# Attention with operand pieces built one batch ahead, and layer-norm statistics of six batches on ScalarE

**Profile.** How to read it: one execution, slowest core, us unless ns; L and a number is a source line. 1 busy time by engine, 2 the same in 40 slices (tenths; PEclk the granted TensorE clock), 3 DMA queues, 4 the chain that set the end, 5 groups by cost and what they waited for, 6 DMA issues and landing times.

```text
span 273.7 us, 8792 instructions
## 1 busy us (share of the span) xinstructions
PE 241.3 (88%) x2772; PEld 174.5 (64%) x2776; DVE 226.6 (83%) x751; ACT 157.1 (57%) x303; POOL 129.6 (47%) x228
## 2 busy tenths in 40 slices
PE   8497988888899889989696889999999999999994
PEld 3244555555555555645454537888979897989892
DVE  4668899899999899999978789979797887979642
ACT  1133766676676677758676636465555465646552
POOL 1736436552653545354756712535453444445351
PEclk9889999999999999999869999999999999999999
DMA  7990000000000000000000000000000000000000
GB/s 218 269 225 2 5 2 4 2 1 2 0 0 0 0 0 0 0 0 0 2 0 4 2 0 1 4 1 19 2 22 0 19 0 19 0 19 19 0 22 19
DMA packets 12562, 6.20 MB, mean 23 GB/s; under 512 B 4521, under 2 KB 12284, under 8 KB 12540
## 3 DMA queue, kind: packets, MB, share of 16 engines
q1 hardware_dynamic: 12246, 5.48, 8.2%
q10 hardware_dynamic: 294, 0.44, 0.5%
HBM read 4.87 MB, written 1.05 MB: 22 GB/s over the span
## 4 chain that ended last, share of the span: by engine, by line
DVE 49%; PE 25%; issue 15%; POOL 3%; DVEq 3%; ACT 2%; DMA 1%; POOLq 0%; SPq 0%; ACTq 0%
DVE negmax L552 12%; DVE negmax L559 4%; PE bank_av L1272 4%; DVE q2T L548 3%; DVE u L879 3%; DVE qcat L774 2%; PE bank_t L1043 2%; DVE choice L714 2%; PE bank_av L1155 2%; DVE qcat L763 2%; PE bank_t L1250 2%; DVE choice L726 2%; PE bank_t L1069 2%; PE bank_s L1030 1%; DMA cs<-ctx_in 1%
## 5 line engine op out<-in xcount | busy, mean ns | idle before, releaser
L914 ACT ACTIVATE prob<-bank_st 128x768 f32<-128x768 f32 x64 | 52.4, 818 | 42.1 <-PE bank_st L1085 42.1
L483 POOL TENSOR_TENSOR hid<-u,spreadc 128x256 f32<-128x256 f32 x64 | 47.1, 740 | 60.6 <-DVE u L879 45.3
L552 DVE TENSOR_REDUCE negmax<-bank_s 128x6 f32<-128x768 f32 x64 | 60.7, 948 | 7.1 <-PE bank_s L1059 6.3
L1272 PE MATMUL bank_av<-hid,w 128*128 128x256 f32 x144 | 45.0, 395 | 0.8 <-POOL hid L483 0.2
L995 ACT ACTIVATE s<-bank_t,bcol 128x256 f32<-128x256 f32 x48 | 22.8, 475 | 31.8 <-PE bank_t L1252 31.8
L908 ACT COPY qkT<-bank_t 128x1024 bf16<-128x1024 bf16 x32 | 32.2, 1007 | 9.4 <-PE bank_t L1043 9.2
L879 DVE SCALAR_TENSOR_TENSOR u<-bank_t,bcol,s 128x256 f32<-128x256 f32 x48 | 23.1, 481 | 14.3 <-ACT s L995 14.1
L1250 PE MATMUL bank_t<-xTh,w13h 128*128 (+1 forms) x96 | 34.2, 356 | 0.3 <-ACT spreadc L1009 0.2
L1252 PE MATMUL bank_t<-xTh,w13l 128*128 (+1 forms) x96 | 27.1, 282 | 0.0
L1251 PE MATMUL bank_t<-xTl,w13h 128*128 (+1 forms) x96 | 26.9, 281 | 0.0
L1069 PE MATMUL bank_t<-identb,qcat 128*128 128x128 bf16 x128 | 13.0, 226 | 14.4 <-DVE qcat L774 14.0
(11 more groups left out here) (154 smaller groups left out, 653.0 us busy)
## 6 DMA issues: line engine op xcount, KB each, us to landing
w<-We_in SPq DMA_DIRECT2D x3, 512.0 KB, 5.5
y_out<-outb SPq DMA_DIRECT2D x8, 128.0 KB, 1.8
xs<-x_in SPq DMA_DIRECT2D x1, 896.0 KB, 7.2
cs<-ctx_in SPq DMA_DIRECT2D x1, 896.0 KB, 9.7
spreadf<-spread_in SPq DMA_DIRECT2D x1, 512.0 KB
maskf<-masks_in ACTq DMA_DIRECT2D x1, 320.0 KB, 4.0
w<-ws_in SPq DMA_DIRECT2D x3, 64.0 KB, 4.1
xs<-x_in SPq DMA_DIRECT2D x1, 128.0 KB, 2.9
```

The source lines that it names most:

```text
L483: g.tensor_tensor(hid[:, slot, :], u[:, slot, :], spreadc[:, slot, :], ALU.mult).then_inc(hid_done, 1)
L552: v.tensor_reduce(negmax[:, j % 2, 2 * a:2 * a + 2, :], bank_s[:, :, 0:3 * P].rearrange("p h (n s) -> p h n s", s=P), AX_X, ALU.max, negat ...
L914: s.activation(prob[:, j % 2, 2 * a:2 * a + 2, :], bank_st[:, :, 0:3 * P], ACT.Exp).then_inc(exp_done, 1)
L1272: last = mm(ps_y, w2[:, k, :], hid[:, k % SLOTS, :], start=k == 0, stop=k == RCH, skip_group_check=True)
```

**Old kernel.**

| | before |
|---|---|
| median of three runs | 275.73 us (273.96 to 276.04) |
| profiled execution, its own time | 275.54 us |
| its span | 273.7 us |
| TensorE matmul busy | 241.3 us, 88% |
| VectorE busy | 226.6 us, 83% |
| ScalarE busy | 157.1 us, 57% |
| GpSimd busy | 129.6 us, 47% |
| chain of work that ended last | VectorE 49%, TensorE 25%, issue 15% |
| stretch 70 to 90 us (attention) | TensorE 17.63, VectorE 18.77, ScalarE 13.58, GpSimd 9.63 us of 20 |
| stretch 130 to 140 us | TensorE 7.61, VectorE 8.61 us of 10, granted clock 0.75 |

**Computes.**

```python
def attn(q, k, v):                       # q = layernorm(x), k = v = ctx
    scores = einsum('bhtd,bhsd->bhts', qh, kh) / sqrt(dh)
    attn = softmax(scores + bias[None], axis=-1)      # bias: -inf for s > t, else slope_h * (s - t)
    return einsum('bhts,bhsd->bhtd', attn, vh)
x = x + tanh(g_xattn[0]) * attn(layernorm(x), ctx, ctx)
x = x + tanh(g_ffn[0]) * ffn(layernorm(x))   # softmax gate, 2 of 4 groups, top 2 of 16 experts, plus shared
```

**Modification.** All tiles of pieces get two buffers, alternating by batch, and are built for a whole batch at once (previously for half a batch, one buffer each half). GpSimd takes the keys and values straight from the input tile `cs`: the copy `kin` is gone, and the copy into `vcat` moves from VectorE to GpSimd. ScalarE makes sums and squared sums of batches 2 to 7 in the first two units. The output transposes of two units share one bank; VectorE reads them once for two units, multiplied by the gate, and GpSimd adds them to `xs` (`residual`). In TensorE's turn the second transposes move from behind the first half of the scores to behind the second half of the shifted scores; on VectorE the copy `q2T` moves behind the second maximum. The attention's loop over batches is written out for all batches. The first queries' pieces are built by VectorE, and `maskb` is copied by ScalarE.

```diff
+            for b in range(B + 1):        # attention; the experts keep the former loop
+                body(b, b % 2)
# GpSimd
-            def build_k(b, half):
-                    pool.wait_ge(t_done, UPB * (b - 1) + 2 * half + 2).then_inc(pool_passed, 1)
-                pool.wait_ge(kin_ready, b + 1).then_inc(pool_passed, 1)
+            def build_k(b, odd):
+                if not isinstance(b, int) or b > 1:
+                    pool.wait_ge(t_done, UPB * (b - 1)).then_inc(pool_passed, 1)
...
+            def make_v(b, odd):
...
+                g.tensor_scalar(vcat[:, odd, :, :, 0:DH].rearrange("p n h d -> p (n h) d"),
+                                cs[:, tiles(b), :].rearrange("p n (h d) -> p (n h) d", d=DH), 1.0, 1.0,
+                                ALU.mult, ALU.mult).then_inc(v_ready, 1)
...
+            def residual(b, pair):
+                m = 2 * b + pair
+                pool.wait_ge(o_read, m + 1)
+                columns = slice(pair * 2 * HPU * DH, (pair + 1) * 2 * HPU * DH)
+                rows = xs[:, tiles(b), columns].rearrange("p n (u c) -> p u n c", u=2)
+                g.tensor_tensor(rows, onorm[:, pair, :, :].rearrange("p (u n) c -> p u n c", u=2), rows,
+                                ALU.add).then_inc(x1_ready, 1)
...
-                    if j == 0 and exists(b):
-                        build_q(b, 1)
-                        if exists(b + 1):
+                    if j == 0 and exists(b + 1):
+                        build_k(b + 1, 1 - odd)
+                        if b == 0:
                             power(b + 1)
                     if j == 1 and exists(b + 1):
-                        build_k(b + 1, 0)
+                        build_q(b + 1, 1 - odd)
+                    if j % 2 == 1 and exists(b - 1):
+                        residual(b - 1, j // 2)
                     if j == 2 and exists(b + 1):
-                        build_q(b + 1, 0)
-                    if j == 3 and exists(b + 1):
-                        build_k(b + 1, 1)
+                        make_v(b + 1, 1 - odd)
+                    if j == 3 and b == 0:
+                        late_power()
...
             for group in range(len(STAT_GROUPS) - 1):
                 power2(group)
                 normalise(group)
                 if group in (0, 2):
                     low_weights(group // 2)
+                if group in (3, 4):
+                    residual(B - 1, group - 3)
# VectorE
                     if exists(b):
                         maximum(b, j, 0)
-                    if j == 1 and exists(b + 1):
-                        variance(b + 1)
-                    if exists(pb):
-                        second_q(pb, pj)
-                    if j == 0 and exists(b + 1):
-                        make_kin(b + 1)
-                        tile_stats(b + 1, 0)
...
-                    if j == 2 and exists(b + 1):
+                    if j == 1 and exists(b + 1):
                         make_qhat(b + 1)
-                    if j == 3 and exists(b):
-                        for half in range(HALVES):
-                            make_v(b, half)
                     if exists(b):
                         maximum(b, j, 1)
+                    if exists(pb):
+                        second_q(pb, pj)
...
-                    if exists(ob):
-                        dve.wait_ge(o_read, on + 1)
-                        columns = slice(oj * HPU * DH, (oj + 1) * HPU * DH)
-                        v.scalar_tensor_tensor(xs[:, tiles(ob), columns], onorm[:, :, :], tg[:, 0:1],
-                                               xs[:, tiles(ob), columns], ALU.mult, ALU.add).then_inc(x1_ready, 1)
# ScalarE
+            def late_sums():
+                act.wait_ge(xr_in, 16)
+                for t in range(EARLY, TILES):
+                    last = s.activation(xh[:, t, :], xs[:, t, :], ACT.Identity, accum_out=late_sum[:, t:t + 1])
...
+            def late_squares():
+                act.wait_ge(late_centred, 1)
+                for t in range(EARLY, TILES):
+                    last = s.activation(xh[:, t, :], xs[:, t, :], ACT.Square, bias=late_mean[:, t:t + 1],
+                                        accum_out=late_square[:, t:t + 1])
# TensorE
                     if exists(b):
                         scores(b, j, 0)
-                    if exists(pb):
-                        second(pb, pj)
                     if exists(eb):
                         scores_t(eb, ej, 0)
...
                     if exists(eb):
                         scores_t(eb, ej, 1)
+                    if exists(pb):
+                        second(pb, pj, odd if j > 0 else 1 - odd)
                     if exists(ab):
...
-                        values(ab, aj)
+                        values(ab, aj, odd if j == UPB - 1 else 1 - odd)
```

More of the change, by code:

```diff
@@ L71 @@
 WARM_UP = 20
+EARLY = 2 * TPB
 SLOTS = 3
@@ L150, in program @@
         rstd = sb("rstd", [P, TPB])
[L151 to L157, removed]
+        late_sum = sb("late_sum", [P, TILES])
+        late_mean = sb("late_mean", [P, TILES])
+        late_square = sb("late_square", [P, TILES])
+        late_var = sb("late_var", [P, TILES])
+        late_rstd = sb("late_rstd", [P, TILES])
+        qhat = sb("qhat", [P, TPB, D])
+        qrest = sb("qrest", [P, TPB * H, DH])
+        krest = sb("krest", [P, TPB * H, DH])
+        qcat = sb("qcat", [P, 2, TPB, H, ROWS], BF16)
+        kcat = sb("kcat", [P, 2, TPB, H, ROWS], BF16)
+        vcat = sb("vcat", [P, 2, TPB, H, QUAD])
         qkT = sb("qkT", [P, UPB, 2, 2 * SEQ], BF16)
@@ L369, in _, with parts @@
             g = nc.gpsimd
-            def parts(b, half, src, rest, cat, places, step, built):
+            def parts(b, v, rest, cat, places, step, built):
                 high, middle, low = places
-                v = src[:, half, :, :].rearrange("p n (h d) -> p (n h) d", d=DH)
-                rows = cat[:, half, :, :, :].rearrange("p n h r -> p (n h) r")[:, :, 0:QK].rearrange(
-                    "p h (c d) -> p h c d", d=DH)
+                rows = cat.rearrange("p n h r -> p (n h) r")[:, :, 0:QK].rearrange("p h (c d) -> p h c d", d=DH)
                 def at(first, stride, copies):
@@ L383, in copy @@
                     return g.tensor_scalar(at(*where), value.unsqueeze(2).to_broadcast(
-                        [P, TPB * HPH, where[2], DH]), 1.0, 1.0, ALU.mult, ALU.mult)
-                n = 3 * (HALVES * b + half)
+                        [P, TPB * H, where[2], DH]), 1.0, 1.0, ALU.mult, ALU.mult)
+                n = 3 * b
                 copy(high, v).then_inc(step, 1)
@@ L411, in power, with late_power @@
                 g.tensor_tensor(rstd[:, :], var8[:, :], minus_half[:, 0:TPB], ALU.pow).then_inc(rstd_ready, 1)
+            def late_power():
+                pool.wait_ge(late_squared, 1)
+                g.tensor_scalar(late_var[:, EARLY:], late_square[:, EARLY:], DH / D, DH * EPS, ALU.mult,
+                                ALU.add).then_inc(late_var_ready, 1)
+                pool.wait_ge(late_var_ready, 1)
+                g.tensor_tensor(late_rstd[:, EARLY:], late_var[:, EARLY:], minus_half[:, EARLY:],
+                                ALU.pow).then_inc(late_ready, 1)
+            def residual(b, pair):
[5 more added lines that the diff above has]
+                                ALU.add).then_inc(x1_ready, 1)
             pool.wait_ge(half_set, 1)
+            power(0)
+            pool.wait_ge(c0_in, 16)
+            pool.wait_ge(krows_set, 1)
             build_k(0, 0)
-            power(0)
-            build_q(0, 0)
-            build_k(0, 1)
+            make_v(0, 0)
             def low_weights(m):
@@ L529, in make_qhat @@
             def make_qhat(b):
+                wait(dve, q_built, b)
+                if b > 1:
+                    dve.wait_ge(late_ready, 1)
+                    for n in range(TPB):
+                        t = TPB * b + n
+                        last = v.tensor_scalar(qhat[:, n, :], xs[:, t, :], late_mean[:, t:t + 1], late_rstd[:, t:t + 1],
+                                               ALU.add, ALU.mult)
+                    last.then_inc(qhat_ready, 1)
+                    return
                 dve.wait_ge(rstd_ready, b + 1)
-                wait(dve, q_built, HALVES * b)
@@ L532, in make_qhat, with build_q0 @@
                 for n in range(TPB):
-                    last = v.tensor_scalar(qhat[:, :, n, :], xs[:, bass.ds(TPB * b + n, 1), :].rearrange(
-                        "p n (f e) -> p (n f) e", f=HALVES), mv[:, n, 0:1], rstd[:, n:n + 1], ALU.subtract, ALU.mult)
+                    last = v.tensor_scalar(qhat[:, n, :], xs[:, bass.ds(TPB * b + n, 1), :].rearrange("p n d -> p (n d)"),
+                                           mv[:, n, 0:1], rstd[:, n:n + 1], ALU.subtract, ALU.mult)
                 last.then_inc(qhat_ready, 1)
[L537 to L541, removed]
+            def build_q0():
+                rows = qcat[:, 0, :, :, :].rearrange("p n h r -> p (n h) r")[:, :, 0:QK].rearrange(
```

(102 more changed lines are left out.)

115 lines of the change are left out of this document (55 added, 60 removed).

**Predicted.** The prediction took VectorE to set attention's pace, with TensorE the limit after the change. From 275.7 us it took 10 for units, 1 for the start and 5 for the last batch, and added 6 for the tail: 266 us, between 259 and 273.

**Effect.** Change in run time: +3.6%.

The changed kernel takes 285.63 us (median of four runs, 284.81 to 286.16), against 275.88 us for the kernel before beside it (273.96 to 277.31): a ratio of 1.0355, with a 95% interval of 1.0286 to 1.0424. It is slower, by some 10 us.

The account below looks back on a forecast made before the run.

Parts of the forecast that it names:

- charge for the tail: After the last attention unit: some 20 us of GpSimd work follows its wait for batch 6's residual; 6 us charged.
- shorter units: Attention units before the last batch: 0.36 us gained on each of 28 units, 10 us.
- the start: First batch: its pieces are built on two engines, which should win 1 us.
- the last batch: Last attention batch: moving GpSimd's 2.62 us for low weights behind the last units frees up to 5 us.
- VectorE sets the pace: In attention before the change: VectorE is the limit, busy 18.77 of 20 us between 70 and 90 us.
- the wait taken out of TensorE's turn: In attention units: TensorE's turn no longer contains the wait for freshly written maxima; no separate size given.
- The size per unit: Attention after the change: TensorE becomes the limit and a unit takes an estimated 3.6 us.
- the prediction's way to slower: GpSimd's whole-batch operations hold up VectorE, units stay near 4.0 us, serial tail costs 8 us more: 279 us.
- The chance of 0.07 for slower by over 1%: Whole kernel: chance 0.07 for slower by over 1%, beside 0.82 for faster by over 1% and 0.11 for within 1%.

**Why the prediction of 266 us was wrong.**

**Main cause.** The kernel became slower because the change put the additions of the attention's result to the residual `xs` into GpSimd's queue ahead of work that does not need them. The normalisation of batches 0 to 2 and the low parts of two weight tiles, which GpSimd used to do during the last attention batch, from 130.3 us on, now stood behind the addition for the second half of batch 6, which could start only at 140.5 us; two more additions, of batch 7, stood ahead of the normalisation of batches 4 to 6. TensorE takes the normalised tokens in a fixed order ahead of the rest of attention, and waited 13.6 us for them between 130 and 175 us. The passage from the last unit's first maximum to the first product of the experts grew from 26.2 to 40.8 us, more than the whole loss of 10 us. With only the order of GpSimd's queue changed, so that normalisations and low parts stand ahead of the additions again, the same operations on the same engines took 26.9 us there, and the kernel 273.0 us instead of 285.6, 1% less than before the change (ratio 0.9895, interval 0.9865 to 0.9924). Putting back only the part in front of the addition for batch 6 gave 32.4 us and 279.8: some 8 us belong to the late start and some 6 to the other two additions, a split that is uncertain by 2 us, since the trace behind it is of an execution 2.1 us slower than its median.

The Trainium skill, PSUM — Partial Sum Buffer, section "Engine vs sequencer instructions", says that the queues of ScalarE, VectorE and GpSimd are strictly first in, first out. The traces agree: GpSimd idled 7.48 us in front of an addition with ready work behind it.

**The charge for the tail.** The prediction added 275.7 - 10 - 1 - 5 + 6 = 266 us: 10 for shorter units, 1 for the start, 5 for the last batch, and a charge of 6 for what follows the last unit. It saw this path, counted some 20 us of serial work on GpSimd behind the wait for batch 6, and charged 6 us against the old end. This is the term that failed most: it measured 14.6 us. It summed GpSimd's busy time and left out what the order of the queues shows. GpSimd waits in between as well (1.54 and 3.26 us for the additions of batch 7), since the outputs that these need stand on TensorE behind token transposes that wait for GpSimd: the two engines take turns. And what TensorE still had of attention was not hidden under GpSimd's work but was done piece by piece between these waits, partly at a low clock, 0.74 between 140 and 150 us. With 14.6 in place of 6 the sum gives 274 us. The start makes it 5.2 us longer (4.2 lost where 1 was to be won), the units 4.5 (5.5 won, not 10) and the last batch 1.4 (3.6, not 5), and with 0.3 for the experts it comes to the measured 285.6, but for rounding.

**The start.** The prediction expected 1 us from it. The first maximum does come 3.2 us earlier, but the first batch then takes 22.6 us instead of 15.3, a loss of 4.2 us in sum. The prediction took no account of two memsets that the change moves from the time before the first maximum, where VectorE waits anyway, to between two maxima. They take 1.34 and 1.76 us, TensorE waits 2.74 and 2.97 us in front of the scores behind them, and the granted clock is 0.72 between 30 and 40 us. With the memsets moved back alone, TensorE waited 0.83 and 0.15 us at these places, the clock was 1.00 from 20 to 40 us, the first batch took 16.3 us and the kernel 281.8; the start up to the second batch was then 0.7 us shorter than before the change, near the forecast of 1. The statistics that ScalarE took on, 24 operations in the same units, were the more conspicuous suspect; with them left out, and the memsets still in place, the kernel took 285.6 us, no less.

**What bounds attention.** The prediction said that VectorE sets the pace, because it was busy 18.77 of 20 us. The runs don't bear this out. With the load taken off VectorE, but the second transposes and their copy at their old places, a unit took 3.98 us against 4.00 before, and VectorE idled 8.7 of 60 us for scores. TensorE waited for the rows with the new maxima in nearly every unit, before and in that run (5.9 and 5.7 us of 60). That points to a chain: second maximum, its rows in `qcat`, second transposes on TensorE, second half of the scores, next maximum; VectorE's load beside it counted for little on balance. It is not shown that it counted for nothing: in that run the unit in which GpSimd builds the queries' pieces of a whole batch took 4.58 us and the other three 3.7 on average, so that a gain by the relief and a loss by the larger GpSimd operations may have cancelled. No run has the relief without these. The prediction did name the other half, the wait taken out of TensorE's turn, which is the effective part: with the transposes alone put back the unit went from 3.77 to 4.10 us, with their copy on VectorE put back too to 3.98. Whether the new order would have gained as much without the relief was not tried.

**The size per unit.** Forecast 3.6 us, measured 3.77: 5.5 us for 24 units, where 0.36 us each over 28 units gave 10 (4.0 less 3.6 would be 0.4). The gap is in one unit of four: the others take 3.5 to 3.7 us, the one in which GpSimd builds the queries' pieces 4.25. There VectorE's small operations in SBUF stretch: the one that writes the low part of the maxima to `qcat` takes 0.55 us beside GpSimd and 0.17 us alone. VectorE makes the normalised queries in the same unit (0.58 us), and no run separates the two. That GpSimd's longer operations hold VectorE up was the prediction's way to slower; it exists, but 4.25 in place of 3.62 us once a batch is 0.16 us a unit, and the units did not stay near 4.0. The Trainium skill, SBUF — State Buffer, section "Who interferes with whom", states that a VectorE instruction with two inputs in SBUF contends with a GpSimd instruction that reads SBUF, over a pair of ports that it calls an exclusive lock. The trace before agrees: the minimum over `negmax`, 0.17 us alone, took 2.38 us beside the low weights, which GpSimd worked on from 132.43 us for 2.62 us, and ended with them:

```profile
132.69 2.38 DVE L559 TENSOR_TENSOR negmax<-negmax 128x4 f32<-128x4 f32 x1
```

**The last batch.** The prediction expected up to 5 us from moving GpSimd's low weights out of it, since a stall of VectorE and TensorE coincides with them. Right in direction: without them its units took 11.5 us from first to last instead of 15.1, 3.6 us less. This gain was bought with the tail: with the low weights back in the batch it took 13.3 us and the kernel was 12.6 us faster all the same.

The chance of 0.07 for slower by over 1% was too low: tail and start were priced from busy time, and not from what stands behind what in each queue. The run with GpSimd's order put right, at 273.0 us, still has the memsets between the maxima; the two repairs were not tried together. If their gains add, 273.0 - 3.8 is an estimate of 269 us for both.

**What to carry to other kernels.**

When an operation moves to another engine, list what stands behind it in that engine's queue and ask when the operation's own input comes: the wait is paid by everything behind it, 12.6 us of kernel time here for additions of 0.45 us each. An engine at 94% busy is not thereby shown to be the limit; see whether its operations lie on a chain through another engine, and price what is taken off the chain apart from what is taken off beside it. Fixed work at the start belongs where the engine waits, not between two operations that another engine waits for.

**What the runs showed of the hardware that was not expected.**

A short hold-up of TensorE cost more than its length: memsets of 3.3 us in sum made the first batch 6.3 us longer, and the kernel 3.8. TensorE's waits grew by 4.7 us, and the granted clock was 0.84 and 0.72 in the two stretches of 10 us from 20 us on, where it was 1.00 with the memsets moved. Filler products of the same shape took 2.31 us for five at the lower of the two levels (1.2 GHz) and 1.25 us at the higher (2.4 GHz).

On ScalarE an activation with an accumulator is two instructions in the trace, and a dozen of them follow one another every 0.29 us for 128 elements:

```profile
13.56 0.31 ACT L994 ACTIVATE xh<-xs 128x128 f32<-128x128 f32 x1
...
13.77 0.19 ACT L994 ACTIVATION_READ_ACCUMULATOR xh<-xs 128x1 f32 x1
13.86 0.30 ACT L994 ACTIVATE xh<-xs 128x128 f32<-128x128 f32 x1
```
